# Fourth layer's causal convolution: summed in the PSUM bank of its own input instead of in SBUF

## The chip, the cores and the metric

One core of a Trainium2 chip runs the whole program. The metric is the device time of one execution in microseconds (us). A core has five instruction streams that matter here: TensorE (PE: matmuls and weight loads), VectorE (DVE), ScalarE (ACT), GpSimd (POOL) and SyncE (SP, which issues nearly all DMAs). Each takes its instructions strictly in the order of the program and waits at semaphores.

## The reference

A decoder block of six sublayers over x of shape (4, 512, 256), float32, each followed by a residual sum and a layer norm: a Hyena-like gated convolution, a projection with a mean of the context, a quantised feed-forward layer with a depthwise convolution, a gated causal convolution, a cross attention with 16 heads, and a spectral linear layer. The change is in the fourth:

```python
h = jnp.einsum('bld,df->blf', x, W_in)          # (4, 512, 1024)
a, g = jnp.split(h, 2, axis=-1)                 # 512 channels each
h = a * jax.nn.sigmoid(g)
y = causal depthwise convolution of h, 4 taps, + conv_b
y = jax.nn.silu(y)
return y @ W_out
```

## The kernel before

Four batch elements are worked through in two slots (s = 0, 1) and two rounds (r = 0, 1): slot 0 takes elements 0 and 2, slot 1 elements 1 and 3. Each slot has its own SBUF tiles and four of the eight PSUM banks, one of 128 x 512 fp32 each. Every engine's work is written as a generator for each slot (`batch(s, r)`) which yields after every step; slot 1's is preceded by `prepare()`, which transposes, quantises and centres the weights. `MERGE` holds, for each engine but SP, a string of 0 and 1: the character says from which slot the next step is taken. So the order of the two slots' work on each engine is fixed by hand-out of these strings and by nothing else. In what follows a step of slot 1 is marked by the word slot 1, and the second round is named as such.

PSUM banks go from one use to the next by `TURNS`: bank 0 of a slot serves, in this order, `..., f.0, a.0, a.2, j.0, pT.0, ...`; bank 2 `..., x4.0, a.1, a.3, x5.0, q.0, s.0, ...`; banks 1 and 3 hold `t.0, t.2, j.1` and `t.1, t.3`. `take(name)` on PE waits until the use before has been read (`bank_read`), `side.full(name)` waits until the bank is filled, `read_by` signals the read.

The stages of one element, with the names used below: `x1, u, v, y, o` (first layer), `x2, e` (second), `x3, g.0` to `g.7`, `amax`, `scale`, `f` in eight chunks (feed-forward; the convolution of `g` is ACT's base tap L942 and DVE's two taps L1416 and L1420, the running maximum of its output is L1408, its quantiser L1442 and L1445), `x4`, `t.m` and `a.m` for m = 0 to 3 and `j` in four chunks (fourth layer), `x5`, `q`, eight attention units `s.i`, `pT.i`, `pv.t`, then `oT, k` (fifth), `x6, m` (sixth).

The fourth layer (512 channels are four chunks m of 128 channels x 512 positions):

- PE fills `t.m` and then `a.m`, each by six matmuls (L643), in the order t.0 a.0 t.1 a.1 t.2 a.2 t.3 a.3, and sums `j` over the four chunks (L624).
- ACT writes tanh of `t.m` to `th` (L962). DVE computes (th + 1) * a into `pad` (L1454, called the gate below); this is the last read of the bank of `a.m`, which `a.m+2` may then fill.
- The convolution is spread over three engines. POOL writes tap 3 and the bias to `aconv` (L1115, SBUF); ACT writes tap 0 to a side tile `side4` of two buffers (L969); POOL adds the two (L1120, signal `mid`); DVE adds taps 2 and 1 in place (L1462). ACT applies Silu to `y4` (L974), on which chunk m of `j` waits.

ACT's functions lie in two sets of tables: Exp of the attention (L990) and Silu (L947 in the feed-forward layer, L974 in the fourth) need different ones. Where the order of ACT's steps goes from one to the other, a table load stands ahead of the first step of the other kind; Tanh stands in either set without one.

Other lines the prediction names: the layer norm's shift (L1290), the first maximum after the second layer's norm (L1386), the layer-norm squares (L850), the last output norm (L890), the attention's L752 (`s`), L760 (`pT`), L770 (`pv`), and L608 (`k`, `m` and `e`).

## Time and profile before

| | us |
|---|---|
| median of three runs | 480.55 (479.9 to 480.75) |
| the profiled execution | 482.32 |
| its span, first to last instruction | 480.5 |
| PE / PE weight load busy | 395.3 / 309.4 |
| DVE busy | 323.6 |
| ACT busy | 280.0 |
| POOL busy | 185.0 |

The profiled execution is 1.8 us above the median of the runs, which is also what lies around its span. Busy time of PE counts overlapping, pipelined matmuls, so it is not a measure of PE at its peak. The granted TensorE clock is 0.94 of full over the span. A stretch of the fourth layer stands four times in the trace: slot 0 at about 140 to 167 us, slot 1 at 193 to 215, slot 0 in the second round at 354 to 381, slot 1 in the second round at 404 to 425.

### The profile page before, as it was taken

How to read it: one execution, taken by the hardware profiler on the slowest of the kernel's cores; microseconds unless marked ns; L12 is line 12 of the kernel's file. 1: busy time of each engine (PE TensorE's matmuls, PEld its weight loads, DVE VectorE, ACT ScalarE, POOL GpSimd, SP SyncE). 2: the span in 40 equal slices, each digit the busy share in tenths (PEclk: the TensorE clock that was granted, in tenths of full speed). 3: DMA queues.
4: the chain of work that ended last, by engine and by line, in shares of the span. 5: the costliest groups of instructions: out<-in, count | busy, mean ns of one | idle time of the engine just before them, and what ended most of it. 6: DMA issues, size and time to landing. Idle time of an engine off the chain costs nothing.

```text
span 480.5 us, 6017 instructions
## 1 busy us (share of the span) xinstructions
PE 395.3 (82%) x2048; PEld 309.4 (64%) x2048; DVE 323.6 (67%) x582; ACT 280.0 (58%) x603; POOL 185.0 (38%) x211
## 2 busy tenths in 40 slices
PE   2839898687688878999997899596798688999995
PEld 1617777565476555887775777475586466877884
DVE  3398925998859976573349544898869896646620
ACT  2322353666478456566664369854497647684476
POOL 4241521706544472541224232606446454810032
PEclk9969989898789898999999999978889999999998
DMA  5992010001000000000010000000000000000002
GB/s 147 250 299 87 0 45 1 1 1 44 0 1 0 1 1 0 1 1 1 0 46 0 1 1 18 26 2 1 0 1 0 0 2 1 1 0 1 1 0 89
DMA packets 17373, 12.91 MB, mean 27 GB/s; under 512 B 6759, under 2 KB 16320, under 8 KB 17344
## 3 DMA queue, kind: packets, MB, share of 16 engines
q1 hardware_dynamic: 16880, 12.32, 8.3%
q10 hardware_dynamic: 144, 0.20, 0.7%
q8 instruction: 17, 0.28, 0.2%
q14 instruction: 12, 0.10, 0.1%
q0 software_dynamic: 320, 0.02, 0.1%
HBM read 10.23 MB, written 2.10 MB: 26 GB/s over the span
## 4 chain that ended last, share of the span: by engine, by line
PE 38%; DVE 35%; ACT 12%; issue 6%; POOL 4%; DMA 3%; SPq 1%; POOLq 0%; ACTq 0%; DVEq 0%
PE bank L608 7%; PE bank L643 7%; DVE arena L1445 4%; DVE arena L1362 4%; PE bank L770 4%; PE bank L752 4%; DVE arena L1442 3%; PE bank L590 3%; PE bank L700 3%; DVE colmax L1408 3%; ACT xn L850 3%; PE bank L624 2%; DVE pad L1416 2%; PE bank L760 2%; DVE arena L1462 2%
## 5 line engine op out<-in xcount | busy, mean ns | idle before, releaser
L1037 POOL TENSOR_TENSOR rstd<-vareps,halfneg 128x2 f32<-128x2 f32 x48 | 35.2, 733 | 181.6 <-ACT xn L850 164.8
L1475 DVE TENSOR_REDUCE smax<-bank 128x8 f32<-128x512 f32 x32 | 22.0, 687 | 31.0 <-PE bank L752 30.9
L624 PE MATMUL bank<-W_out_sb,arena 128*128 128x256 f32 x128 | 31.7, 399 | 8.5 <-ACT arena L974 5.2
L990 ACT ACTIVATE arena<-arena 128x512 f32<-128x512 f32 x32 | 20.0, 625 | 25.6 <-DVE arena L1480 25.6
L624 PEld LDWEIGHTS bank<-W_out_sb,arena 128*128 128x128 f32 x128 | 24.4, 196 | 16.0 <-ACT arena L974 8.1
L752 PE MATMUL bank<-kbd,arena 128*128 128x512 f32 x64 | 34.5, 624 | 0.0
L1416 DVE SCALAR_TENSOR_TENSOR pad<-bank,fcs,pad 128x511 f32<-128x511 f32 x32 | 23.8, 745 | 14.6 <-ACT pad L942 14.6
L1462 DVE SCALAR_TENSOR_TENSOR arena<-pad,acs,arena 128x512 f32<-128x512 f32 x32 | 28.9, 906 | 6.4 <-POOL arena L1120 6.0
L770 PEld LDWEIGHTS bank<-vbd,arena 128*128 128x128 f32 x256 | 31.4, 192 | 2.4 <-DVE arena L1489 1.5
L770 PE MATMUL bank<-vbd,arena 128*128 128x34 f32 x256 | 31.4, 269 | 0.8 <-DVE arena L1489 0.7
L942 ACT ACTIVATE pad<-bank,fc,fcs 128x512 f32<-128x512 f32 x32 | 24.9, 778 | 9.1 <-PE bank L700 6.7
L1066 POOL TENSOR_SCALAR arena<-pad,uc 128x512 f32<-128x512 f32 x16 | 16.1, 1007 | 36.1 <-ACT pad L917 36.1
L760 PEld LDWEIGHTS bank<-eye_sb,arena 128*128 128x128 f32 x128 | 15.5, 145 | 20.3 <-ACT arena L994 14.3
L590 PE MATMUL bank<-eye_sb,xn 128*128 128x128 f32 x128 | 22.5, 305 | 6.8 <-POOL xn L1045 3.2
L760 PE MATMUL bank<-eye_sb,arena 128*128 128x128 f32 x128 | 20.3, 282 | 9.3 <-ACT arena L994 8.7
L1362 DVE SCALAR_TENSOR_TENSOR arena<-pad,uc,arena 128x512 f32<-128x512 f32 x24 | 23.8, 1016 | 4.7 <-POOL arena L1066 4.7
L1115 POOL TENSOR_SCALAR arena<-pad,acs,ac 128x512 f32<-128x512 f32 x16 | 18.3, 1143 | 21.6 <-DVE pad L1454 21.6
L700 PE MATMUL bank<-xlo,w1q 128*128 128x512 f32 (+1 forms) x72 | 24.4, 425 | 2.6 <-DVE xlo L1342 2.6
L700 PE MATMUL bank<-xhi,w1q 128*128 128x512 f32 (+1 forms) x72 | 26.6, 456 | 0.0
L1120 POOL TENSOR_TENSOR arena<-arena 128x512 f32<-128x512 f32 x16 | 22.4, 1399 | 9.6 <-ACT arena L969 9.1
L590 PEld LDWEIGHTS bank<-eye_sb,xn 128*128 128x128 f32 x128 | 16.9, 158 | 13.1 <-issue 9.9
L899 ACT ACTIVATE xhi<-bank 128x512 fp32r<-128x512 f32 x24 | 14.3, 595 | 18.0 <-PE bank L590 17.9
(208 smaller groups left out, 1113.1 us busy)
## 6 DMA issues: line engine op xcount, KB each, us to landing
xin<-in_x_dram SPq DMA_DIRECT2D x4, 512.0 KB, 3.7
arena<-in_L_ffn_w_dram SPq DMA_DIRECT2D x2, 1024.0 KB, 8.9
out_dram<-arena SPq DMA_DIRECT2D x8, 256.0 KB, 2.2
pad<-in_L_attn_W_in_dram SPq DMA_DIRECT2D x2, 512.0 KB, 6.3
arena<-in_L_attn_w_in_dram SPq DMA_DIRECT2D x2, 256.0 KB, 4.3
arena<-in_L_xattn_W_dram SPq DMA_DIRECT2D x1, 512.0 KB, 3.9
W_out_sb<-in_L_attn_W_out_dram SPq DMA_DIRECT2D x1, 512.0 KB, 6.2
arena<-in_dft_dram SPq DMA_DIRECT2D x2, 256.0 KB, 5.7
```

The source lines that it names most:

```text
L590: last = pe.transpose(p[:, k * D + t * P:k * D + (t + 1) * P], src[:, 2 * h + t, k * P:(k + 1) * P], ident)
L608: last = pe.matmul(o, lhs[:, k, tt * P:(tt + 1) * P], weights[:, k, :], start=False, stop=k == KD - 1)
L624: last = pe.matmul(p[tt // 2][:, tt % 2 * D:(tt % 2 + 1) * D], lhs[:, k, tt * P:(tt + 1) * P], weights[:, k, :], start=row is None and k = ...
L643: last = pe.matmul(p[:, cols], w[k], buf[:, k, cols], start=n + k + h == 0, stop=n + k == 3 and cols.stop == S, skip_group_check=True)
L700: last = pe.matmul(p[:, cols], w1q[:, k, m * P:(m + 1) * P], buf[:, k, cols], start=part + k == 0, stop=part + k == 2)
L752: fill(f"s.{i}", pe.matmul(p[:], qT[s][:, g, t * P:(t + 1) * P], kbd[s][:, g, :], start=True, stop=True))
L760: last = pe.transpose(p[:, c * P:(c + 1) * P], prob[s][:, n % 2, c * P:(c + 1) * P], ident)
L770: last = pe.matmul(p[:, j * 2 * VW:(j + 1) * 2 * VW], pT[s][:, n % 2, c * P:(c + 1) * P], vbd[:, b, j, :], start=True, stop=True)
L1037: done(pool.tensor_tensor(rstd[s][:, 2 * h:2 * h + 2], vareps[s][:, 2 * h:2 * h + 2], halfneg[:, 0:2], ALU.pow), "rstd", s)
L1362: tapped[e] = st(vec.scalar_tensor_tensor(uconv[s][:, e, :], pad[s][:, e, 2 + tap:2 + tap + S], uc[:, e, tap:tap + 1], uconv[s][:, e, :], ...
L1416: n = st(vec.scalar_tensor_tensor(c[:, 1:S], g[:, 0:S - 1], fcs[:, m, 0:1], c[:, 1:S], ALU.mult, ALU.add))
L1462: ins = vec.scalar_tensor_tensor(c, pad[s][:, j, 1 + tap:1 + tap + S], acs[:, j, tap:tap + 1], c, ALU.mult, ALU.add)
```

## The change

`aconv` in SBUF, the side tile and POOL's two steps per chunk are no longer used by the fourth layer. ACT writes the base (tap 3 and the bias) from `pad` into the PSUM bank of `a.m`; DVE adds taps 2, 1 and 0 in place in that bank; Silu reads the bank, and is its last reader. `j` waits for the bank's read. The four `MERGE` strings are new ones over their whole length (368, 425, 544 and 190 characters; the diff shows their first line).

```diff
@@ PER_BATCH
-    "side": 2 + KI,
-    "part": 2 + KI,
-    "mid": 8,
+    "side": 2,
+    "part": 2,
+    "mid": 4,
+    "gated": KI,
+    "base": KI,
...
-    "y": KI,
@@ MERGE
     "pe":
-        "111000101001010010001111111111110000101011001111001000111011001111000000010111100110010001100000"
+        "001010110110100010001111111010001111010001011011110010011111010110100000000010001110011100110100"
...
@@ tensor
-                yield from project_chunks("j", y4[s], W_out_sb, KI, lambda k: side.wait("y", k + 1))
+                yield from project_chunks("j", y4[s], W_out_sb, KI, lambda k: side.read(f"a.{k}"))
@@ scalar
                         j = m - 1
-                        side.read(f"a.{j}")
-                        if j >= 2:
-                            side.wait("mid", 4 + j - 1)
-                        done(act.activation(side4[s][:, j % 2, :], pad[s][:, j, 1:1 + S], ACT.Copy,
-                                            scale=acs[:, j, 0:1]), "side", s)
+                        side.wait("gated", j + 1)
+                        done(act.activation(side.psum(f"a.{j}")[:], pad[s][:, j, 4:], ACT.Identity,
+                                            bias=ac[:, j, TAPS1:TAPS1 + 1], scale=acs[:, j, 3:4]), "base", s)
                         yield
                     if m >= 2:
                         side.wait("conv", m - 1)
-                        done(act.activation(y4[s][:, m - 2, :], aconv[s][:, m - 2, :], ACT.Silu), "y", s)
+                        read_by(s, f"a.{m - 2}", act.activation(y4[s][:, m - 2, :], side.psum(f"a.{m - 2}")[:], ACT.Silu))
@@ gpsimd
-                pool.wait_ge(taps_ready, 2)
-                for m in range(KI):
-                    side.read(f"a.{m}")
-                    n = len(SIDE_U) + m + 1
-                    done(pool.tensor_scalar(aconv[s][:, m, :], pad[s][:, m, 4:], acs[:, m, 3:4],
-                                            ac[:, m, TAPS1:TAPS1 + 1], ALU.mult, ALU.add), "part", s)
-                    yield
-                    side.wait("part", n)
-                    side.wait("side", n)
-                    done(pool.tensor_tensor(aconv[s][:, m, :], aconv[s][:, m, :], side4[s][:, m % 2, :], ALU.add),
-                         "mid", s)
-                    yield
@@ vector
-                        read_by(s, f"a.{m}", vec.scalar_tensor_tensor(pad[s][:, m, 4:], th[s][:, m, :], 1.0,
-                                                                      p[:], ALU.add, ALU.mult))
+                        done(vec.scalar_tensor_tensor(pad[s][:, m, 4:], th[s][:, m, :], 1.0, p[:], ALU.add, ALU.mult),
+                             "gated", s)
                         yield
                     if m >= 1:
                         j = m - 1
-                        c = aconv[s][:, j, :]
-                        side.wait("mid", 4 + j + 1)
-                        for tap in (2, 1):
+                        c = side.psum(f"a.{j}")[:]
+                        side.wait("base", j + 1)
+                        for tap in (2, 1, 0):
                             ins = vec.scalar_tensor_tensor(c, pad[s][:, j, 1 + tap:1 + tap + S],
                                                            acs[:, j, tap:tap + 1], c, ALU.mult, ALU.add)
-                            if tap == 2:
+                            if tap:
                                 n = st(ins)
```

What the new strings put where, read off by handing out the steps one after the other (all stand in the order of the engine named):

- PE, slot 1 in the second round. Before: `... f5, [slot 0: s.1], f6, f7, [slot 0: pT.0, s.2, pT.1, pv0], x4.0, [s.3, pT.2], x4.1, [pv1, s.4], t.0, a.0, t.1, a.1, t.2, a.2, t.3, [pT.3], a.3, [pv2, s.5], j0, j1, j2, j3, ...`. After: `f7, [slot 0: q.0, q.1, s.0], x4.0, [s.1, pT.0, s.2, pT.1], x4.1, [pv0, s.3], t.0, a.0, [pT.2, pv1, s.4], t.1, a.1, t.2, [pT.3, pv2, s.5, pT.4, pv3, s.6], a.2, t.3, [pT.5, pv4, s.7, pT.6, pv5], a.3, [pT.7, pv6, pv7, oT.0, oT.1], j0 to j3`.
- PE at the end. Before, the last 14 steps are `k.1` of slot 0, `pT.7, pv6, pv7, oT.0` of slot 1, `x6.0` of slot 0, `oT.1, k.0, k.1` of slot 1, `x6.1, m.0` of slot 0, `x6.0` of slot 1, `m.1` of slot 0, then `x6.1, m.0, m.1` of slot 1. After, slot 0's `m.1` is followed by 16 steps of slot 1 alone: `pT.5, pv4, s.7, pT.6, pv5, pT.7, pv6, pv7, oT.0, oT.1, k.0, k.1, x6.0, x6.1, m.0, m.1`.
- ACT, slot 1 (both rounds are alike). Before, its four Silus follow one another with no Exp between them. After: `Silu 0, [exp5, pT4, exp6], tanh 3, [pT5], base 2, Silu 1, [exp7, pT6], base 3, [pT7], Silu 2, Silu 3` (slot 0's steps in brackets).
- DVE in the start. Before, slot 0's second shift of its first layer norm (L1290) stands behind all of `prepare()` but its last step (`fm`); after, it stands behind the taps' scaling and the first `w2q`, ahead of the other three `w2q`, the centring of `W_out` and `wo`, and the evictions of `kT` and `v`.
- PE in slot 0's fourth layer. Before, `g.0` to `g.2` or more of slot 1 stand ahead of `x4.0`; after, `x4.0, x4.1, t.0, a.0, t.1` stand ahead of slot 1's `g.0` in the first round.

## Rows read from the trace of the kernel before

**Rows 1.** The page's busy times, and PE's and DVE's 40 slices (tenths).
```profile
PE 395.3 (82%) x2048; PEld 309.4 (64%) x2048; DVE 323.6 (67%) x582; ACT 280.0 (58%) x603; POOL 185.0 (38%) x211
...
PE   2839898687688878999997899596798688999995
...
DVE  3398925998859976573349544898869896646620
```

**Rows 2.** Windows: stretch, length, PE, PEld, DVE, ACT, POOL busy, clock, DMA.
```profile
144.00:156.00 12.00, 10.48 (x46) 8.25 (x44) 11.18 (x17) 10.45 (x19) 5.10 (x4) 1.00 0.00 0
...
204.00:216.00 12.00, 12.00 (x63) 9.62 (x61) 9.03 (x15) 7.20 (x14) 5.14 (x4) 1.00 0.00 1
...
444.00:456.00 12.00, 12.00 (x86) 10.06 (x84) 7.28 (x14) 5.65 (x10) 0.00 (x0) 1.00 0.00 1
```

**Rows 3.** Instruction groups: line, engine, shapes, count, busy, mean ns, idle before.
```profile
L1462 DVE SCALAR_TENSOR_TENSOR arena<-pad,acs,arena 128x512 f32<-128x512 f32 x32 | 28.9, 906 | 6.4 <-POOL arena L1120 6.0
L942 ACT ACTIVATE pad<-bank,fc,fcs 128x512 f32<-128x512 f32 x32 | 24.9, 778 | 9.1 <-PE bank L700 6.7 <-DVE colmax L1408 2.2
...
L969 ACT ACTIVATE arena<-pad,acs 128x512 f32<-128x512 f32 x16 | 11.4, 715 | 0.5 <-DVE pad L1454 0.2
...
L1454 DVE SCALAR_TENSOR_TENSOR pad<-arena,bank 128x512 f32<-128x512 f32 x16 | 10.9, 681 | 6.4 <-PE bank L643 6.2
```

**Rows 4.** Min/median/max ns of single lines: L1462, L1416, L1408.
```profile
L1462 DVE SCALAR_TENSOR_TENSOR arena<-pad,acs,arena x32: 734/753/1791, 148.9 to 421.3; 128x512 f32<-128x512 f32 x32
...
L1416 DVE SCALAR_TENSOR_TENSOR pad<-bank,fcs,pad x32: 736/749/751, 80.5 to 372.5; 128x511 f32<-128x511 f32 x32
...
L1408 DVE TENSOR_TENSOR colmax<-colmax,pad x24: 674/686/1755, 98.9 to 379.2; 128x512 f32<-128x512 f32 x24
```

**Rows 5.** Slot 0's stretches, DVE busy (count): L1462, then L1408.
```profile
140.00:170.00 30.00, 7.34 (x8) 0.94 0.00 0
...
350.00:382.00 32.00, 8.17 (x8) 0.98 0.00 1
...
140.00:170.00 30.00, 6.54 (x7) 0.94 0.00 0
...
350.00:382.00 32.00, 5.65 (x7) 0.98 0.00 1
```

**Rows 6.** Timeline of DVE, start: two shifts, first maximum, first feed-forward tap.
```profile
54.97 0.15 DVE L1290 SCALAR_TENSOR_TENSOR shift<-total,rstd 128x2 f32<-128x2 f32 x1
...
59.72 0.16 DVE L1290 SCALAR_TENSOR_TENSOR shift<-total,rstd 128x2 f32<-128x2 f32 x1
68.79 0.69 DVE L1386 TENSOR_REDUCE amax<-xn 128x2 f32<-128x512 f32 x1 [8.91 <-ACT xn L890]
...
80.52 0.75 DVE L1416 SCALAR_TENSOR_TENSOR pad<-bank,fcs,pad 128x511 f32<-128x511 f32 x1 [1.87 <-ACT pad L942]
```

**Rows 7.** ACT's table loads: two groups, then the timeline around one.
```profile
L990 ACT ACT_TABLE_LOAD x4 | 5.1, 1283 | 0.1
L974 ACT ACT_TABLE_LOAD x2 | 2.6, 1283 | 0.0
...
422.73 1.28 ACT L990 ACT_TABLE_LOAD   x1
424.02 0.63 ACT L990 ACTIVATE arena<-arena 128x512 f32<-128x512 f32 x1
```

**Rows 8.** The chain that ended last, 404 to 440: start, us, what.
```profile
404.54 7.23 PE bank L643 x36
...
429.76 3.57 PE bank L741 x16
...
437.24 0.86 PE bank L752 x2
438.54 0.81 PE bank L770 x8
```

**Rows 9.** Timeline, end: the last four matmuls of PE.
```profile
474.13 1.03 PE L608 MATMUL bank<-fm,xT 128*128 128x256 f32 x4
```

32 lines of the change are left out of this document (16 added, 16 removed).

## The prediction

> **What bounds the kernel now.** I read the page's slices first, then busy time in 12 us windows, then the chain that ended last, and only then the lines of the fourth layer. The slices show two kinds of stretch that alternate [rows 1]: where PE has a 9 and DVE a 3 to 7, a slot is in its attention and PE sets the pace; where DVE has an 8 or 9, a slot is in its feed-forward layer and DVE sets it. The fourth layer stands in both. Slot 0's meets slot 1's feed-forward layer, and in 144 to 156 DVE is busy for 11.18 of 12 us; slot 1's meets slot 0's attention, and in 204 to 216 PE is busy for all 12 [rows 2]. PE's digits are 9 in every slice from 408 to 468, as in 444 to 456 with 12.00 [rows 1, 2], and its last matmuls start at 474.13, so that about 5.3 us of norm and store follow them (480.5 less 474.13 and 1.03) [rows 9]. POOL is busy for 185.0 us of 480.5 and is nowhere full [rows 1]. So POOL's steps are worth only what they hold up: 6.0 us of DVE's waits in all four stretches, and the taps that they slow down [rows 3].
>
> **The operations, by their price.** Off POOL go 32 steps; nothing waits for the time itself. ACT's side tap (715 ns, SBUF to SBUF, one scale) becomes the base with bias and scale into PSUM. Nearest rows: 715 and, with bias and scale, 778 [rows 3]; at 778 it costs 16 x 0.06 = 1.0 us of ACT more, at 715 nothing. DVE gets 16 more taps. A tap that reads and writes the same bank stands nowhere in the trace. From below it is bounded by the gate, 681 ns with one input in PSUM [rows 3], from above by the tap with one input in PSUM, at most 751 [rows 4]; I take 0.75, so 12.0 us, 3.0 for each stretch. All 48 taps at 0.68 would be 3.4 us less.
>
> Against that stands relief. L1462 takes 734 ns at its fastest and up to 1791; L1408, the same engine with both inputs in SBUF, 674 to 1755; L1416, with one input in PSUM, never leaves 736 to 751 [rows 4]. What is slow is what has two SBUF inputs while POOL works. In slot 0's stretches L1462 lies over 8 x 0.753 by 1.3 and 2.1 us, and L1408 over 7 x 0.686 by 1.7 and 0.9 [rows 4, 5]: 3.0 in each, as much as the added taps cost. DVE's net there is nil. The Trainium skill (SBUF — State Buffer, "Who interferes with whom") says that a DVE instruction with two SBUF inputs contends with a GpSimd instruction that reads SBUF, and one with a single SBUF input does not; the trace agrees. The Trainium skill (VectorE: DVE Perf Modes, on the TRN2 errata) speaks against the change: it prices a PSUM source at 120 fixed cycles against 58; as an estimate by its 0.96 GHz clock that is 65 ns a tap, 3.1 us for 48, where the rows have 745 to 751 for either kind.
>
> **The wait that is added.** The bank of `a.m` is now free only after Silu. `a.2` on PE waits for gate, base, three taps and Silu of chunk 0: 0.68 + 0.78 + 2.25 + 0.63 [rows 3, 4, 7], 4.3 us, where it waited for the gate alone. Behind `a.2` on PE are queued `t.3` and all of the other slot's steps; for these wait DVE's next attention unit and ACT's Exp. The new strings cover this with work of the other slot: between `t.2` and `a.2` of slot 1 they put six attention steps of slot 0, worth 0.81 to 0.86 each but for one short transpose [rows 8], about 4.7 us, so most of the wait is hidden. If the cover is gone, 4.3 us per chunk show on PE, at two chunks a stretch.
>
> **Table loads.** This interleaving has a price of its own. Silus of slot 1 now have Exps of slot 0 between them: Silu 0, exp 5, Silu 1, exp 7, Silu 2, then Exp of slot 1. Counting the change of kind through ACT's whole order gives 8 switches before and 16 after; the trace has 8 loads, of which six are in the two groups shown [rows 7]. Eight more at 1.28 us are 10.3 us of ACT, 5.1 in each of slot 1's stretches. The Activation after a load starts as it ends (422.73 + 1.28, next at 424.02) [rows 7], so a switch costs 1.28. The Trainium skill (ScalarE: Activation LUTs, "What ACT_TABLE_LOAD costs") gives 1283 ns and a drain of 1380 behind it; the first agrees, the second doesn't show here, and by it the eight would be 21 us.
>
> **The sum, by parts of the span.** PE, DVE and ACT get wholly new orders, which move more than the taps do.
> - Start. The second shift stood at 59.72, 4.75 us behind the first, with the first maximum at 68.79 after 8.91 us of idle DVE and the first feed-forward tap at 80.52 [rows 6]. It now stands ahead of that preparation, whose work fills the idle time. Some comes back: preparation stands between the two maxima and a weight copy ahead of ACT's norm. Gain between 0 and 8.9; I take 4.5.
> - Slot 0's stretches. DVE's own work is unchanged (above), but it had 5 and 4 tenths of a slice idle at 132 to 144 and 348 to 360 [rows 1], some 5 us each. Slot 0's fourth layer now starts ahead of slot 1's feed-forward layer and uses about half: -2.5 each, between -4.5 and +1.5.
> - Slot 1's first stretch to the second round. PE's `q` (3.57), two `s` (0.86 each) and a transpose of slot 0 are moved from before to behind slot 1's last `f`, so from where PE had gaps to where it has none: +5.7. Slot 1's `m` and `x6` come ahead of slot 0's `g.0` of the second round: four pieces of 1.03, which overlap a little [rows 9], and two short ones, +4.8. Loads and bank waits leave PE idle for about 3. Of these 13.5 some 5.5 are taken up by gaps that PE had in the slices at 252, 264 and 300 (7, 8 and 5 tenths busy [rows 1]): +8, between +3 and +13.
> - Slot 1's second stretch to the end. `q` and two `s` are again moved into PE's full part, 3.57 + 1.72 = +5.3 [rows 8]. Walking the three engines' orders by these prices through the stretch, PE stands idle before `a.3` and `pT.7` (the loads ahead of Silu 1 and exp 7) and before `oT.1`: +2.7; at the start of slot 1's attention, now nearly alone, +1. At the end slot 1 has 16 PE steps by itself. Their chain is `s.7` 0.86 [rows 8], two DVE passes over the bank, each priced as the gate at 0.68 [rows 3], Exp 0.63 [rows 7], a transpose and a copy (as estimates, half a `pv` and one Exp), `pv` 0.81, then `oT`, `k`, norm, `x6`, `m`: about 19 us from `pT.5` on, for 15 us of PE's work: +4. The last chunk's convolution is shorter, 0.78 + 0.75 in place of POOL's two steps: -1.5. Together +11.5, between +6 and +17. This cover is what the old order had: its last `k` and norms of slot 1 lay beside slot 0's `m`.
>
> -4.5 - 5 + 8 + 11.5 = +10.0. Against the profiled execution's own 482.32 this is 492.3; that execution lies 1.8 above the median of 480.55, so for the median I predict 490.5.
>
> **Rivals.**
> 1. The gains decide. PE's bank waits are all covered, the loads fall into ACT's idle time (it is busy for 58%), the start gives its full 8.9 and slot 0's stretches 9: -8.9 - 9 + 4 + 8 = -6, 474.5. For it: DVE sheds its slow taps just where it is the bound, and PE's gaps before 192 sum to far more. Against it: the solo tail, which no cover shortens.
> 2. The loads decide. Each of the eight stands in the way of an Exp or a Silu for which PE has nothing else. This decides once ACT reaches the load after the other slot's subtraction is done; then the eight cost their 10.3 instead of the 2.7 or so that I count in each of two stretches: +5 to the sum, 495.5, and with the upper ends of the two late parts 502. Against it: many loads begin while taps are still under way. By the Trainium skill's drain (named above) the time would be about 506.
> 3. The taps in PSUM are slower than any row, by 0.3 us or more, because ACT and DVE take turns on a bank: 48 x 0.3, half of it in DVE-bound stretches, +7: 497.5.
> 4. Nothing moves: all is covered and the tail is paid by the start, 480.5.
>
> **Chances.** Forecast (484 to 497) 0.56, rival 1 (below 479.6) 0.22, rival 2 0.10, rival 3 0.05, rival 4 0.05, the rest between. Forecast's own range is 484 to 497; with 8 in 10 it must reach into rival 1: 476 to 500. A difference under 0.2%, about 1 us, can't be told from no change: faster 0.22, same 0.05, slower 0.73.
>
> **What would show it.** 16 table loads, two thirds of the new ones with Exp or Silu directly behind. DVE's taps all within 0.68 to 0.76 and L1408's maximum gone from slot 0's stretches; DVE's busy time at 323.6 + 12 - 7 = 329, POOL's at 185 - 41 = 144. The first feed-forward tap near 76. PE idle in the last 25 us of the span by 9 us instead of 5. I am wrong if slot 0's last `m` is not about 20 us ahead of slot 1's, or if PE in 396 to 430 has no gap before `a.3`: then it is rival 1.

## The result and the profile after

The changed kernel takes 517.8 us in the median of four runs (515.6 to 519.66), the kernel before 480.44 beside it (479.9 to 480.75): 1.0728 times as long, 95% interval 1.068 to 1.0777. That is 37 us slower where the forecast had 10, and outside its range. The profiled execution took 518.37 us, with a span of 516.5 and a mean granted clock of 0.913 instead of 0.940.

The page of the changed kernel, busy times and slices of PE and DVE, to be laid beside [rows 1]:

```profile
PE 408.6 (79%) x2048; PEld 314.7 (61%) x2048; DVE 330.1 (64%) x598; ACT 292.4 (57%) x612; POOL 145.6 (28%) x179
...
PE   4538989676784779899999997668875689998984
...
DVE  3398578878579854762376349985789845843520
```

DVE and POOL have about the busy times that were forecast (329 and 144). What is new stands in the slices (12.9 us each): PE has a 4 at 155 to 168 us and a 5 and 6 at 387 to 413, where DVE has a 9 and then 9 and 8. These are the ends of slot 0's two fourth-layer stretches. In [rows 1] PE has nothing below 6 in the places that answer to them. Windows of the changed kernel: stretch, its length, PE, PEld, DVE, ACT and POOL busy, clock, DMA:

```profile
144.00:156.00 12.00, 9.90 (x42) 7.42 (x40) 10.19 (x16) 8.11 (x15) 0.00 (x0) 1.00 0.00 0
...
204.00:216.00 12.00, 11.63 (x61) 8.21 (x61) 8.08 (x13) 7.70 (x11) 0.00 (x0) 1.00 0.01 2
...
384.00:396.00 12.00, 4.06 (x15) 2.69 (x15) 11.82 (x19) 8.40 (x15) 0.00 (x0) 0.87 0.00 0
...
444.00:456.00 12.00, 10.72 (x68) 8.64 (x67) 10.26 (x18) 10.29 (x15) 0.00 (x0) 0.93 0.00 0
...
491.50:516.50 25.00, 15.60 (x95) 12.13 (x94) 4.03 (x8) 12.96 (x36) 4.42 (x7) 0.98 0.12 43
```

The three windows of [rows 2] look harmless (by 444 us they hold other work than before): the forecast read where the old kernel was full, and there little is lost. The loss is in the fourth line, in slot 0's second fourth-layer stretch: PE is busy for 4 of 12 us while DVE has 11.8. The last line is the last 25 us of the span: PE idle for 9.4, as forecast.

Groups of the changed kernel that answer to [rows 3], with the matmuls that fill `t` and `a`; columns as in [rows 3]:

```profile
L1449 DVE SCALAR_TENSOR_TENSOR bank<-pad,acs,bank 128x512 f32<-128x512 f32 x48 | 36.0, 751 | 0.8
L644 PE MATMUL bank<-xhi,W_in_top 128*128 128x512 f32 (+1 forms) x72 | 23.4, 417 | 5.8 <-ACT arena L973 5.8
L968 ACT ACTIVATE bank<-pad,ac,acs 128x512 f32<-128x512 f32 x16 | 12.4, 777 | 0.1
L1441 DVE SCALAR_TENSOR_TENSOR pad<-arena,bank 128x512 f32<-128x512 f32 x16 | 10.9, 682 | 9.5 <-PE bank L644 6.5 <-ACT arena L963 2.9
```

Minimum, median and maximum of the in-place tap, the feed-forward tap and, in slot 0's first stretch alone, the running maximum, to be laid beside [rows 4]:

```profile
L1449 DVE SCALAR_TENSOR_TENSOR bank<-pad,acs,bank x48: 745/750/757, 146.9 to 455.7; 128x512 f32<-128x512 f32 x48
...
L1403 DVE SCALAR_TENSOR_TENSOR pad<-bank,fcs,pad x32: 737/745/750, 76.0 to 393.7; 128x511 f32<-128x511 f32 x32
...
L1395 DVE TENSOR_TENSOR colmax<-colmax,pad x6: 680/682/692, 159.8 to 170.8; 128x512 f32<-128x512 f32 x6
```

So each price per instruction held: tap 751 ns (0.75 taken), base 777 (0.778), gate 682 (0.68), and in slot 0's stretch the slow running maxima are gone (last row: six of them, 692 ns at most). PE's wait for Silu (L973) ahead of `a.2` and `a.3`, which is the wait that the forecast counted, is 5.8 us in the whole span. There is one more wait that it left out. Bank 0 goes on from `a.2` to `j.0`, so the first chunk of `j` now waits for Silu 2 and no longer for the gate alone. In slot 0's first stretch PE starts `j` right after Silu 2's end (164.51 and 0.58):

```profile
164.51 0.58 ACT L973 ACTIVATE arena<-bank 128x512 f32<-128x512 f32 x1
...
165.19 6.51 PE L625 MATMUL bank<-W_out_sb,arena 128*128 128x256 f32 x16 [6.14 <-issue]
```

The view names no releaser here and prints `issue`; the bank's turn and the times of the two rows tell it. With 5.20 us ahead of `j0` in slot 0's second stretch this makes 11.3 us of idle PE, and in e4, which has the same orders without the held bank, PE isn't idle there at all. Nothing that the forecast priced by the piece explains 37 us. The question for the runs was therefore where the rest is: in the operations, in the held bank, in the table loads, or in the new orders, and in which part of them.

### The profile page after: what moved, and what is told of

Read it like the earlier page. It is cut to its first block, busy times and chain, and to the rows that moved or that the text cites. A ratio compares the mean times of both kernels' runs of the same rounds, so it can differ in the third digit from the quotient of the medians.

```text
span 516.5 us, 5982 instructions
## 1 busy us (share of the span) xinstructions
PE 408.6 (79%) x2048; PEld 314.7 (61%) x2048; DVE 330.1 (64%) x598; ACT 292.4 (57%) x612; POOL 145.6 (28%) x179
## 4 chain that ended last, share of the span: by engine, by line
PE 48%; DVE 24%; ACT 15%; issue 6%; DMA 3%; POOL 2%; SPq 0%; POOLq 0%; ACTq 0%; DVEq 0%
PE bank L644 10%; PE bank L625 9%; PE bank L609 6%; PE bank L771 4%; PE bank L591 4%; PE bank L753 4%; ACT xn L851 4%; DVE arena L1432 3%; DVE arena L1429 3%; PE bank L761 2%; PE bank L701 2%; PE bank L675 2%; DVE arena L1349 2%; DVE bank L1449 2%; DMA colmax<-hrow 2%
## 5 line engine op out<-in xcount | busy, mean ns | idle before, releaser
L1462 DVE TENSOR_REDUCE smax<-bank 128x8 f32<-128x512 f32 x32 | 22.1, 690 | 42.0 <-PE bank L753 41.9
L1104 POOL TENSOR_TENSOR arena<-arena,colmax 128x512 f32<-128x512 f32 x16 | 23.3, 1474 | 82.1 <-ACT colmax L955 82.1
L625 PE MATMUL bank<-W_out_sb,arena 128*128 128x256 f32 x128 | 35.8, 444 | 11.3 <-issue 11.3
L625 PEld LDWEIGHTS bank<-W_out_sb,arena 128*128 128x128 f32 x128 | 28.6, 229 | 17.0 <-issue 12.1
L1449 DVE SCALAR_TENSOR_TENSOR bank<-pad,acs,bank 128x512 f32<-128x512 f32 x48 | 36.0, 751 | 0.8
L625 PE MATMUL bank<-w2q,arena 128*128 128x256 bf16 x128 | 23.0, 334 | 13.3 <-DVE arena L1432 13.3
L591 PE MATMUL bank<-eye_sb,xn 128*128 128x128 f32 x128 | 24.2, 319 | 10.9 <-POOL xn L1047 5.1
L851 ACT ACTIVATE xn<-res,eps_bias 128x256 f32<-128x256 f32 x32 | 15.9, 497 | 29.1 <-DVE res L1303 29.1
L948 ACT ACTIVATE arena<-pad 128x512 f32<-128x512 f32 x32 | 20.1, 629 | 18.5 <-DVE pad L1407 18.5
L644 PE MATMUL bank<-xhi,W_in_top 128*128 128x512 f32 (+1 forms) x72 | 23.4, 417 | 5.8 <-ACT arena L973 5.8
L625 PEld LDWEIGHTS bank<-w2q,arena 128*128 128x128 bf16 x128 | 14.0, 118 | 21.1 <-DVE arena L1432 11.1
L1303 DVE TENSOR_TENSOR res<-bank,xn 128x512 f32<-128x512 f32 x16 | 10.9, 689 | 24.2 <-PE bank L609 12.2
L1065 POOL TENSOR_SCALAR arena<-pad,uc 128x512 f32<-128x512 f32 x16 | 16.2, 1015 | 32.8 <-ACT pad L918 32.8
L761 PEld LDWEIGHTS bank<-eye_sb,arena 128*128 128x128 f32 x128 | 15.4, 144 | 16.4 <-ACT arena L993 7.8
```

Of the source, the lines that this page charges most:

```text
L591: last = pe.transpose(p[:, k * D + t * P:k * D + (t + 1) * P], src[:, 2 * h + t, k * P:(k + 1) * P], ident)
L625: last = pe.matmul(p[tt // 2][:, tt % 2 * D:(tt % 2 + 1) * D], lhs[:, k, tt * P:(tt + 1) * P], weights[:, k, :], start=row is None and k = ...
L644: last = pe.matmul(p[:, cols], w[k], buf[:, k, cols], start=n + k + h == 0, stop=n + k == 3 and cols.stop == S, skip_group_check=True)
L761: last = pe.transpose(p[:, c * P:(c + 1) * P], prob[s][:, n % 2, c * P:(c + 1) * P], ident)
L851: ins = act.activation(to[:, t, :], tile(t), ACT.Square, bias=bias(t), scale=D ** -0.5, accum_out=vareps[s][:, t:t + 1])
L1449: ins = vec.scalar_tensor_tensor(c, pad[s][:, j, 1 + tap:1 + tap + S], acs[:, j, tap:tap + 1], c, ALU.mult, ALU.add)
```

## The experiments

Times are medians, and ratios are to the kernel before on the same chip, which had a median of 480.4 to 483.4 there. Where times of different chips are set side by side, the ratio times 480.5 is used. "Old orders" are the four `MERGE` strings of the kernel before, without the steps that POOL no longer has and with a third tap per chunk on DVE; "new orders" are those of the change.

### Operations, bank and orders apart: e1 to e4

e1 has all changed operations with the old orders (in the second round one Silu of slot 0 stands one place earlier on ACT, since slot 1's feed-forward would else wait for it in a circle). e2 has the old operations with the new orders. e3 and e4 have a middle form, ACT's base and DVE's three taps as in the change but summed in SBUF, so that the gate stays the bank's last reader:

```diff
-                        done(act.activation(side.psum(f"a.{j}")[:], pad[s][:, j, 4:], ACT.Identity,
+                        done(act.activation(aconv[s][:, j, :], pad[s][:, j, 4:], ACT.Identity,
...
-                        done(vec.scalar_tensor_tensor(pad[s][:, m, 4:], th[s][:, m, :], 1.0, p[:], ALU.add, ALU.mult),
-                             "gated", s)
+                        read_by(s, f"a.{m}", vec.scalar_tensor_tensor(pad[s][:, m, 4:], th[s][:, m, :], 1.0, p[:],
+                                                                      ALU.add, ALU.mult))
...
-                        c = side.psum(f"a.{j}")[:]
+                        c = aconv[s][:, j, :]
```

> The changed operations (base and all taps in the bank of a.m, the bank free after Silu) in the engines' old orders: each added tap stands right behind tap 1, POOL's two steps are dropped from its order, and in the second round slot 0's Silu 0 stands ahead of slot 1's gmid 7, without which PE, ACT and DVE would wait for one another. Theory A, the new orders are the loss (after stands 36 us behind before although every operation costs what was forecast): then the old orders give before's time plus the net price of the operations, 478 to 488 us, with 8 table loads instead of 17. Theory B, the bank that is held until Silu is the loss, and the new orders were laid around it: in the old orders PE meets the bare wait for a.2 and a.3 behind the convolution of chunk 0 and 1, 0.68 + 0.78 + 2.25 + 0.63 = 4.3 us each, two a stretch, four stretches, 34 us, and in the stretches where DVE is full the wait is longer still: 510 to 530 us. My forecast's own account (loads, solo tail and moved steps, 10 us in sum, none of them in this kernel) would have 480 to 485.

> The operations of before (POOL's base and add, two taps in SBUF, bank of a.m free at the gate) in the new orders of PE, ACT and DVE; the added tap is left out, ACT's side tap stands where the base stands, POOL's base and add stand ahead of its steps of the fourth norm. Theory A (the new orders are the loss): 508 to 520 us, as after. Theory B (the bank is the loss): the orders alone cost what they move, the table loads and the later start of slot 1, 485 to 498 us. By the account of my forecast: the loads, the moved steps and the tail without the bank waits, about 488 to 492 us.

> The same split of work as the change (ACT the base with bias and scale, DVE three taps, POOL nothing), but base and sum stand in SBUF, so that the bank of a.m is free at the gate as before; the old orders. It differs from the kernel with the bank in the old orders by the bank alone. Theory A: 476 to 486 us, no better than the bank in the old orders. Theory B: 476 to 486 us, 25 us or more below the bank in the old orders. If POOL's relief is worth what the forecast says (3 us in each of slot 0's stretches against 3 us of added taps), it lies within 3 us of before; the taps should then stand at 0.74 to 0.76 us without the slow instances, up to 1.79, of before.

> Base and sum in SBUF as in the kernel before this one, bank free at the gate, but the orders of after. It differs from after by the wait for the bank alone. Theory A: the wait for the bank is covered by the new orders, so taking it away changes little, 508 to 518 us. Theory B: the wait is most of the loss, 485 to 500 us. PE's waits for Silu ahead of a.2 and a.3 (5.8 us on the matmuls, 9.0 on the weight loads in after) must go in either case; what they release is the question.

| | old orders | new orders |
|---|---|---|
| old operations (POOL) | 480.44 (before) | e2 522.8, ratio 1.0811 [1.0744, 1.0877] |
| base and three taps in SBUF | e3 484.82, 1.0019 [0.9971, 1.0068] | e4 514.33, 1.0642 [1.0583, 1.0702] |
| the same in the bank | e1 535.01, 1.1082 [1.1014, 1.115] | after 517.8, 1.0728 [1.068, 1.0777] |

Three readings. The operations alone change nothing that can be measured (e3). Holding the bank costs 50 us in the old orders (e3 to e1) and only 3.5 in the new (e4 to after; their intervals overlap a little). And the new orders, which take the bank's wait away, cost 30 us by themselves (e3 to e4), 40 with the old operations. The change trades a wait of 50 us for orders that cost 30.

How the bank makes its 50 us is seen in e1. PE's timeline at slot 0's first stretch: start, us, what, and in brackets the idle time before it and who ended it.

```profile
149.24 0.62 PE L700 MATMUL bank<-xlo,w1q 128*128 128x512 f32 x2
154.59 1.22 PE L643 MATMUL bank<-xhi,W_in_top 128*128 128x512 f32 x2 [4.72 <-ACT arena L972]
155.60 1.05 PE L643 MATMUL bank<-xhi,W_in_lo 128*128 128x512 f32 x2
...
162.66 1.22 PE L643 MATMUL bank<-xhi,W_in_top 128*128 128x512 f32 x2 [2.91 <-ACT arena L972]
...
169.37 1.10 PE L624 MATMUL bank<-W_out_sb,arena 128*128 128x256 f32 x2 [3.78 <-issue]
```

The same piece of e3, where `a.2` and `a.3` follow without a gap:

```profile
147.84 0.62 PE L643 MATMUL bank<-xhi,W_in_top 128*128 128x512 f32 x2
...
154.34 2.03 PE L624 MATMUL bank<-W_out_sb,arena 128*128 128x256 f32 x4 [2.22 <-DVE pad L1440]
```

`a.2` waits 4.72 us for Silu 0, `a.3` 2.91 for Silu 1, and `j` 3.78 where it waits 2.22 in e3; it starts 0.1 us after the end of Silu 2, as in the changed kernel. The forecast's price of an uncovered chunk, 4.3, is right for the first. What it missed is behind the gap: the pair of matmuls that took 0.62 takes 1.22 and 1.05. Windows of e1's PE: stretch, length, PE busy (count), granted clock, DMA:

```profile
140.00:150.00 10.00, 9.81 (x47) 1.00 0.00 0
150.00:154.50 4.50, 0.00 (x0) 0.77 0.00 2
154.50:159.00 4.50, 4.41 (x10) 0.50 0.00 0
```

PE was idle for 4.7 us, and then worked at the lower of its two levels (0.50 of full, 1.2 GHz) for 4.4 us. By the starts of the same steps in e3 and e1, slot 0's first stretch is 10.9 us longer from `t.0` to `j3`, slot 1's first 14.7, slot 0's second 14.3 and slot 1's second 12.2: 52 us. Two chunks at 4.3 would be 8.6 each. The group of these matmuls in e1, over the whole span:

```profile
L643 PE MATMUL bank<-xhi,W_in_top 128*128 128x512 f32 (+1 forms) x72 | 26.2, 460 | 26.7 <-ACT arena L972 26.7
```

In e3 the same group has no idle time and 381 ns a matmul. So of 52 us some 27 are the wait for `a.2` and `a.3`. Ahead of `j0` PE is idle for another 13.4 us in the four stretches, each time until Silu 2 has ended, where in e3 it is idle for 7.8 at all of `j`. The rest goes with the slower matmuls and with what waits behind PE: DVE's gate waits 38.6 us for PE's `a` in e1 and 6.3 in e3, and in that time DVE, which works in order, does nothing of the other slot either.

### Which part of the new orders costs: e5 to e8

All four have the operations of e3 and the new orders up to a cut, the old ones after it. The cuts lie at slot 0's first `f7` and slot 1's `e` (e5), at slot 0's first `j3` and slot 1's `f7` (e6), at the end of slot 0's first round and slot 1's first `j3` (e7), and at slot 0's second `j3` and slot 1's second `f7` (e8). e4 is the whole. As an example, PE's order at the end of slot 0's first stretch, e5 (old) and e6 (new); * marks slot 1:

```diff
- *g.6 *g.7 a.2 t.3 a.3 j0 j1 j2 j3 *amax *scale x5.0 x5.1 q.0 *f0 q.1 *f1 *f2 s.0 *f3
+ a.2 t.3 *g.5 *g.6 a.3 *g.7 j0 j1 *amax *scale j2 *f0 j3 *f1 *f2 ... *f7 x5.0 x5.1 q.0 q.1 s.0
```

> One of four kernels that take the new orders up to a point and the old ones from there; base and sum in SBUF as in the two kernels before, which stand at 484.8 us (old orders) and 514.3 (new). Here only the start is new: slot 0 up to the last f of its first feed-forward layer, slot 1 up to its quantised second layer. My forecast's term for it: -4.5 us, between -8.9 and 0, so 480 (476 to 485). The rival account, read off the two traces, goes by slot 1, on which the end hangs: slot 1's first transposes start at 80.29 in after instead of 75.98, so the start costs 4.3 us: 489.

> New orders up to the end of slot 0's first fourth layer and slot 1's first feed-forward layer, old ones from there. Forecast's terms so far: -4.5 - 2.5 = -7.0, so 478 (474 to 486). The account by the traces: slot 0's last j ends 11.9 us later in after, its attention starts 15.5 us later, while slot 1's last f ends 5.8 later; the old orders behind it want slot 0's attention beside slot 1's fourth layer, so most of it is paid: 492 to 500.

> New orders up to slot 0's second layer of the second round and slot 1's last m of the first, old ones from there. Forecast's terms so far: -7.0 + 8 = +1.0, so 486 (480 to 492). The account by the traces: slot 1's first transposes of the second round start 9.8 us later in after, slot 0's g.0 17.9 later; less the 3.5 that the bank itself costs in the new orders: 492 to 500.

> New orders up to the end of slot 0's second fourth layer and slot 1's second feed-forward layer; only the last stretch (slot 1's fourth layer beside slot 0's attention, and the tail) is old. Forecast's terms so far: +1.0 - 2.5 = -1.5, so 483 (478 to 492), and the rest, 11.5 (6 to 17), comes in the last stretch. The account by the traces: slot 1's t.0 starts 24.4 us later in after, less 3.5: 503 to 508, and some 10 us are left for the last stretch. So both say the same of the last stretch, and differ by 20 us on what is ahead of it.

| part | run that adds it | median, ratio | step, us | forecast |
|---|---|---|---|---|
| the operations, in SBUF | e3 | 484.82, 1.0019 | +0.9 | 0 |
| start | e5 | 486.45, 1.0066 [1.0037, 1.0096] | +2.3 | -4.5 |
| slot 0's first stretch | e6 | 493.47, 1.0214 [1.0155, 1.0272] | +7.1 | -2.5 |
| slot 1's first stretch to the second round | e7 | 493.89, 1.0226 [1.0172, 1.028] | +0.6 | +8 |
| slot 0's second stretch | e8 | 506.29, 1.0453 [1.0372, 1.0534] | +10.9 | -2.5 |
| slot 1's second stretch to the end | e4 | 514.33, 1.0642 [1.0583, 1.0702] | +9.1 | +11.5 |
| the bank | after | 517.8, 1.0728 [1.068, 1.0777] | +4.1 | in the others |

A step is the difference of two ratios times 480.5, and with intervals of 0.3 to 0.8% on each it is good to some 3 to 5 us. The sum is 35.0. Slot 0's two stretches hold 18 of it; the forecast had them as a gain of 5.

A step also depends on the order behind the cut. Slot 1's first `t.0` starts 9.6 us later in e6 than in e5, but only 1.8 later in e7, where the new order stands behind the same stretch; in the second round it starts 14.0 us later in e8 than in e7, and 7.5 later in e4. So the ladder doesn't settle how the 7.7 us of e6 and e7 divide between the two parts, nor how the 20.0 of e8 and e4 do. Taken in pairs the forecast had +5.5 and +9.

What happens there, windows of e5 (slot 0's first stretch in the old order):

```profile
160.00:170.00 10.00, 9.01 (x30) 6.84 (x29) 9.05 (x14) 3.88 (x8) 0.00 (x0) 0.66 0.00 0
```

and of e6 (in the new order):

```profile
160.00:170.00 10.00, 0.16 (x1) 0.00 (x0) 9.75 (x16) 6.67 (x12) 0.00 (x0) 0.71 0.00 1
...
170.00:180.00 10.00, 7.98 (x31) 6.24 (x32) 7.50 (x10) 1.11 (x2) 5.10 (x4) 0.61 0.01 2
```

In the old order PE works for 9.0 of these 10 us, on slot 0's `j`, while DVE does slot 1's maxima. In the new order PE is idle for 9.8 of 10 us. By the starts of the steps, slot 0's `t.0` is 6.9 us earlier in e6 than in e5, but `j3` is 9.9 later and `s.0` 10.8 later. The forecast hoped that the early `t.0` would fill idle time of DVE ahead of the stretch. DVE's windows of e5 and then e6 (stretch, length, busy, clock, DMA) show that it doesn't; slot 1's `g.0` has moved back by 9.8 us instead (130.7 to 140.5):

```profile
126.00:150.00 24.00, 17.23 (x38) 0.86 0.00 1
```

```profile
126.00:150.00 24.00, 16.12 (x37) 0.86 0.00 1
```

At the other end of the stretch, taps 1 and 0 of chunk 3 now stand on DVE behind slot 1's last maxima and `amax`, and the residual sums of `j` behind five quantiser steps; on ACT Silu 3 and slot 0's norm stand behind slot 1's last `abs` and its `scale` copy; on PE `j2` stands behind slot 1's `amax` and `scale`. So `j` ends after slot 1's whole maximum instead of beside it. In e4's waits (engine, what waits for whom: us, times, longest) the same is one row:

```profile
PE bank L709 <- DVE colmax L1395: 24.9, 4, 10.6
```

The transposes of slot 1's maxima wait 24.9 us for DVE, and all that is queued on PE behind them waits too, slot 0's `j2` and `j3` first. In the kernel before, PE waits 2.8 us in all for these maxima. In the changed kernel it is 4.4: there PE has spent the time already, ahead of `j0`, waiting for Silu 2. Its first `j3` starts at 177.56, that of e4 at 178.99, so in this stretch the bank's wait lies inside the hole that the orders make, which fits the small step of 4.1 us for the bank. What is lost afterwards is seen at slot 0's `q` in PE's timeline of e5:

```profile
174.63 3.14 PE L741 MATMUL bank<-xT,wq_sb 128*128 128x256 f32 x8
```

and of e6:

```profile
187.93 3.69 PE L741 MATMUL bank<-xT,wq_sb 128*128 128x256 f32 x16 [0.34 <-ACT xT L842]
```

`q` starts 13 us later. Slot 1's second `x4` transpose, which stands behind `q` on PE in both kernels, starts at 201.05 in e6 and 191.41 in e5, 9.6 later, and all that follows is late with it: by e6's end it is still 7.8.

The second round repeats this. e7 (old order there) and then e8 (new):

```profile
384.00:396.00 12.00, 7.33 (x36) 5.32 (x34) 10.20 (x19) 7.51 (x19) 2.59 (x4) 1.00 0.00 1
```

```profile
384.00:396.00 12.00, 1.99 (x10) 1.38 (x8) 11.89 (x19) 7.68 (x13) 0.00 (x0) 0.77 0.00 1
396.00:408.00 12.00, 10.68 (x43) 8.76 (x44) 9.40 (x13) 1.27 (x3) 5.77 (x4) 0.66 0.01 1
```

PE 2.0 of 12 us, then at a granted clock of 0.66 for the next 12. From e7 to e8 `j3` comes 15.2 us later, the second transpose of `x5` 16.2, slot 1's second of `x4` 13.9 and its last `m` 13.8. Engines that used to work at the same time on two slots now take turns.

### The table loads: e9

The changed kernel with Tanh in place of the fourth layer's Silu (so the output is another one), which needs no change of table:

```diff
-                        read_by(s, f"a.{m - 2}", act.activation(y4[s][:, m - 2, :], side.psum(f"a.{m - 2}")[:], ACT.Silu))
+                        read_by(s, f"a.{m - 2}", act.activation(y4[s][:, m - 2, :], side.psum(f"a.{m - 2}")[:], ACT.Tanh))
```

> After with one word changed: the fourth layer's 16 Silus are Tanhs (its result is another one, the work the same), which stand in the table of Exp as in that of Silu, so ACT switches 5 times in place of 17. Priced by the row of a load (1.28 us) the 12 are 15.4 us of ACT. My forecast had some 2.7 us of the loads' time on the path in the second of slot 1's stretches and about 3, with the bank waits, in the first: by it 512 to 514 us from 517.8. The rival of my forecast that the loads decide: each in the way of an Exp or a Silu, 502 to 507. If the loads are all in ACT's idle time: 517.

ACT's table loads of the changed kernel (the two largest groups of five):

```profile
L989 ACT ACT_TABLE_LOAD x8 | 10.3, 1283 | 0.1
L973 ACT ACT_TABLE_LOAD x6 | 7.7, 1283 | 0.1
```

In e9 five are left in all. Twelve loads fewer, 15.4 us of ACT, change 517.8 to 516.0; the ratios 1.0728 and 1.0676 have intervals that overlap, and their difference is 2.5 us. Rival 2 falls: loads are cheap where ACT has idle time. Nor does a drain show behind a load. ACT's timeline of the changed kernel around two of them:

```profile
440.21 1.28 ACT L973 ACT_TABLE_LOAD   x1
441.50 0.60 ACT L973 ACTIVATE arena<-bank 128x512 f32<-128x512 f32 x1
442.11 1.28 ACT L989 ACT_TABLE_LOAD   x1
443.41 0.63 ACT L989 ACTIVATE arena<-arena 128x512 f32<-128x512 f32 x1
```

### Which half of slot 0's stretch: e13, e14, e15

e13 is e5 with the new orders of slot 0's first stretch up to chunk 2's gate, e14 is e5 with them from there on. e15 is e6 with chunk 3 moved forward: its taps ahead of slot 1's last maxima on DVE, Silu 3 earlier on ACT, `j2`, `j3` and `x5` ahead of slot 1's `f` on PE:

```diff
  DVE
- TAP3.2 *gA6 *gB6 *rmax4 *gA7 *gB7 *rmax5 TAP3.1 *rmax6 *rmax7 *amax TAP3.0
+ TAP3.2 TAP3.1 TAP3.0 *gA6 *gB6 *rmax4 *gA7 *gB7 *rmax5 *rmax6 *rmax7 *amax
  PE
- j0 j1 *amax *scale j2 *f0 j3 *f1 *f2 *f3 *f4 *f5 *f6 *f7 x5.0 x5.1
+ j0 j1 j2 j3 *amax *scale *f0 x5.0 x5.1 q.0 q.1 *f1 *f2 *f3 *f4 *f5 *f6 *f7
```

> Slot 0's first stretch cost 7 us between the kernel with the new start (486.5) and the one that is new to the end of the stretch (493.5), both with base and sum in SBUF. Here the new orders end in the middle of it: slot 0 at a.2, gate 2 and Silu 0, slot 1 at g.5; old orders from there. So slot 0's fourth layer still starts 7 us early and slot 1's g.0 10 us late. If the early start of slot 0's fourth layer is the loss (it pushes slot 1's feed-forward layer back, and DVE, the bound there, stands idle ahead of it), this kernel has most of it: 491 to 494 us. If the loss lies in the second half (chunk 3's taps, Silu 3 and the sums of j behind slot 1's maxima and rounding), it has little of it: 485 to 489. My forecast, a gain of 2.5 us for the early start: 482 to 485.

> The complement: new start, the first half of slot 0's stretch in the old orders, the second half (from slot 0's a.2, gate 2 and Silu 0 and slot 1's g.5 on, up to j) in the new, old from there. If the second half is the loss: 491 to 496 us. If the early start is: 486 to 489.

> The kernel that is new to the end of slot 0's stretch (493.5 us) with one thing mended: chunk 3's taps 1 and 0 stand right behind its tap 2, Silu 3 ahead of slot 1's hid 6, j2 and j3 ahead of slot 1's amax on PE, j's two sums ahead of slot 1's hs0 on DVE, and x5 and q right behind slot 1's f0. If it is this queueing behind slot 1's maxima and rounding that costs the 7 us, slot 0's attention starts some 10 us earlier and the time is 486 to 489. If DVE's work is what bounds both slots here, the same work in another order pushes slot 1 back by as much as it brings slot 0 forward: 491 to 496.

e13 took 489.13 us (1.0124 [1.0064, 1.0184]), e14 494.96 (1.0221 [1.0141, 1.0301]), e15 496.69 (1.028 [1.0215, 1.0345]). Against e5 that is +2.8, +7.4 and +10.3 us, against +7.1 for e6. By the medians the second half alone gives all of e6's loss. In e14's window of 160 to 170 us PE is busy for 0.09 us and DVE for 9.55, which is e6's hole. In e15 part of it is filled, and another opens behind it:

```profile
160.00:170.00 10.00, 5.76 (x18) 4.14 (x16) 9.79 (x15) 6.16 (x11) 0.00 (x0) 0.83 0.00 1
170.00:180.00 10.00, 2.32 (x12) 1.26 (x12) 8.18 (x13) 3.90 (x12) 4.20 (x3) 0.74 0.00 0
```

The move that should have mended the stretch made nothing better. `j3` starts 10.2 us earlier than in e6, but `x5` at 183.8, only 2.8 earlier, and 11.3 later than in e5. Two things that e15 left as they were stand between. On ACT slot 0's squares (`sq4`) still come behind slot 1's last `abs` and `scale`, and start at 175.62. On POOL, whose order e15 doesn't touch, slot 0's `rstd` stands behind four quantiser steps of slot 1 (L1103), where in e5 it stands ahead of them. From the timeline of e15:

```profile
175.80 6.26 POOL L1103 TENSOR_TENSOR arena<-arena,colmax 128x512 f32<-128x512 f32 x4 [35.60 <-ACT colmax L954]
...
182.02 0.87 POOL L1035 TENSOR_TENSOR rstd<-vareps,halfneg 128x2 f32<-128x2 f32 x1
...
183.77 1.08 PE L590 MATMUL bank<-eye_sb,xn 128*128 128x128 f32 x4 [4.75 <-POOL xn L1046]
```

The squares are done at 177.7; the rest is POOL. Slot 1's `f` now waits behind `x5` on PE, and its `f3` is 8.6 us later than in e6. One engine's string can't be mended alone. The medians and e14's hole put the loss in the late half, though the intervals of e13 and e14 overlap. That chunk 3's taps are its cause is not shown, and e15 doesn't refute it, since POOL's order stood in the way.

### Orders laid anew: e10 to e12, e16 to e18

If the new orders lose, are there others by which the change pays? In these six runs the orders are chosen by a walk through the engines' queues with the durations of the traces, keeping the swaps that shorten the walk. e10 has the operations in the bank, e11 in SBUF, e12 on POOL. All the strings differ from those of before, at the start too. In e16 to e18 the start is kept as it was, and the walk averages over several levels of PE's clock and counts POOL's slowing of DVE in. As an example of what is moved, slot 0's first stretch in e3 (old) and e16 (new), on PE, DVE and ACT:

```diff
- t.0 a.0 *g.5 t.1 a.1 t.2 *g.6 *g.7 a.2 t.3 a.3
+ t.0 a.0 t.1 a.1 t.2 a.2 *g.6 *g.7 t.3 a.3
- GATE3 TAP2.2 TAP2.1 TAP2.0 *rmax5 TAP3.2 TAP3.1 TAP3.0 *rmax6 *rmax7 j0 j1
+ GATE3 TAP2.2 TAP2.1 TAP2.0 TAP3.2 TAP3.1 TAP3.0 *rmax5 *rmax6 j0 *rmax7 j1
- BASE3 SILU2 *abs6 *abs7 SILU3 sq4.0 sq4.1
+ BASE3 SILU2 SILU3 *abs6 *abs7 sq4.0 sq4.1
```

> The changed operations, with the bank, in orders planned anew from the old ones: steps of one slot moved past the other's, one run at a time, wherever a walk through all engines' orders with the durations of the traces came out shorter. It asks how much of after's 37 us is the choice of its orders and how much is bound to the bank. By that walk it should lie 18 us below after, 500 us (495 to 506). If the bank sets the loss whatever the order, it cannot come near 485; if the orders of after are merely bad, it should.

> The same planning for the operations with base and sum in SBUF (bank free at the gate, nothing on POOL), which stood at 484.8 in the old orders. By the walk some 10 us below that: 475 us (470 to 480), which would be below both kernels. If the old orders leave nothing to gain, 482 to 486.

> The control for the kernel before this one: before's own operations, with orders planned anew in the same way and for as long. By the walk 11 us below before, less what POOL's steps hold up: 472 to 478 us. If it ends level with the SBUF kernel, taking the base and the add off POOL is worth nothing and the gain is the planning; if it ends 3 us or more above, the relief of POOL is worth that.

> The new operations with the convolution in SBUF (as e3), in orders of PE, ACT, DVE and POOL planned a third way: the start as in the kernel before up to the first feed-forward taps, and behind it orders that a walk with the durations of the traces likes best on the mean of several clock levels, POOL's slowing of DVE counted in. The walk gives 464 where it gives 478 for e3's orders. Earlier planned orders came out 18 to 28 us above what was expected of them, about 9 of these in the start, which is kept here. Theory one (the order is the lever, and the start was what spoilt the earlier ones): 466 to 478. Theory two (orders laid by such a walk lose what they promise, and the old order is near the best that this walk can find): 480 to 492.

> The control for e16: the operations of the kernel before, POOL's two steps per chunk included, in orders planned in the same way with the same kept start. The walk gives 469.5 where it gives 482.6 for the kernel before. If what the new operations are worth shows only once the orders are free, this lies 4 to 6 us above e16. If the operations are worth nothing, it lies within 2 us of e16. In the one theory of the orders 470 to 480, in the other 482 to 494.

> The operations of the changed kernel, in the bank, in orders planned in the same way from the old ones with the same kept start. The walk gives 496 where it gives some 508 for the bank operations at best in the old style of order. If the loss is bound to the bank that is held from the gate to Silu, whatever the order: 496 to 520, some 30 us above e16. If the loss came from the two sets of orders that were tried: 480 to 490, near e16.

| operations | orders all new | orders new, start kept |
|---|---|---|
| POOL | e12 507.93, 1.051 [1.045, 1.0571] | e17 485.55, 1.006 [1.003, 1.009] |
| in SBUF | e11 492.12, 1.0181 [1.0106, 1.0255] | e16 477.41, 0.9918 [0.9875, 0.9961] |
| in the bank | e10 535.75, 1.1085 [1.1032, 1.1139] | e18 521.08, 1.0793 [1.0738, 1.0848] |

The first three came out 17 to 36 us above what was expected. In the start they lost some us at once: slot 0's first-layer `y` begins 7.3 us later in e11 than in e3 (42.62 for 35.32). In 24 to 36 us the DMA engines are busy for 0.99 of the time in e12 as in the kernel before, but move 198 instead of 298 GB/s; which transfer is late stays open, and in e10, with 297 GB/s there, the `y` is late too. The second three keep the old start. e16 beats the kernel before by 0.8% (interval 0.4 to 1.25%), and its control e17, the old operations with orders laid in the same way, does not. The two differ by 1.4%, 6.8 us, where the walk had 5.5 between them. That the new division of work between ACT, DVE and POOL is worth this much isn't shown: each of the two has its own orders, and the walk's own times for them (464 and 469.5) were 13 and 16 us too low, so part of the 6.8 may be the luck of the orders. In the old orders the same division was worth nothing (e3). But e18, the bank form laid in the same way, is at 1.0793, 42 us above e16. PE's timeline of e18, in slot 0's first stretch, shows the wait of e1 once more:

```profile
148.72 1.22 PE L643 MATMUL bank<-xhi,W_in_top 128*128 128x512 f32 x2 [3.47 <-ACT arena L972]
...
155.38 1.22 PE L643 MATMUL bank<-xhi,W_in_top 128*128 128x512 f32 x2 [2.35 <-ACT arena L972]
...
162.10 8.67 PE L624 MATMUL bank<-W_out_sb,arena 128*128 128x256 f32 x32 [3.79 <-issue]
```

With four sets of orders the bank form stands at 535.0, 535.75, 521.1 and 517.8 us: in e1 and e18 its wait is open, and in the changed kernel it is covered by orders that cost nearly as much. The SBUF form has 484.8, 492.1, 477.4 and 514.3. No order was found in which the bank form comes within 7% of the kernel before; that none exists isn't shown. PE's slices in e16, the fastest kernel here:

```profile
PE   2729888687697798999987899596698698999995
```

This is nearly the row of [rows 1], with no 4 or 5 inside slot 0's fourth layer. Its span is 478.2, 3.5 us less than e3's, and slot 1's first `x4` is already 3.8 us earlier: nothing is won behind that. Of all these kernels e16 is the fastest: it takes the fourth layer's steps off POOL, and leaves the bank free at the gate.

## Why the prediction was wrong, point by point

- **Direction and prices.** Slower was right (0.73). Every price of a single operation held: the tap in place at 0.751 (0.75), the base at 0.777 (0.778), the table loads at 1.28 each (17 of them, nine more than before and not eight), DVE busy 330.1 (329), POOL 145.6 (144), the slow running maxima gone from slot 0's stretches. "DVE's net there is nil" holds within e3's interval, -0.3 to +0.7%: the operations cost 0.9 us. Rival 3 (slow taps in PSUM, 497.5) falls with the 751 ns.
- **Start, -4.5: failed.** It measured +2.3 (e5), good to some 3 us, so a gain of 4.5 is excluded and no change is not. What was forecast for slot 0's first steps came true: in DVE's timeline of the changed kernel, to be laid beside [rows 6], the first maximum is at 61.77 instead of 68.79 and the first feed-forward tap at 75.97 instead of 80.52.

```profile
61.77 0.69 DVE L1373 TENSOR_REDUCE amax<-xn 128x2 f32<-128x512 f32 x1 [4.72 <-ACT xn L891]
...
75.97 0.75 DVE L1403 SCALAR_TENSOR_TENSOR pad<-bank,fcs,pad 128x511 f32<-128x511 f32 x1 [1.55 <-ACT pad L943]
```

  But the preparation that was moved back belongs to slot 1's stream, and slot 1's first `x1` starts at 80.19 instead of 75.98, 4.2 later. Slot 1 ends the kernel. Nor does slot 0 keep its gain: in e5 its `g.0` starts 2.3 us earlier than in e3, but its `f7` 1.9 later and its `t.0` 4.1 later; which step takes the gain back is open. The forecast asked what slot 0 gains at its first taps and not who waits for the steps that give way.
- **Slot 0's stretches, -2.5 each: failed, and this is the step that made the miss.** They measured +7.1 and +10.9, by the ladder 23 of the 25 us between the forecast's +10 and the +35 (in pairs with the parts behind them, which don't depend on these two cuts: +7.7 for +5.5 and +20.0 for +9). The forecast took the idle tenths of DVE ahead of the stretch as the thing to win. `t.0` came 6.9 us earlier, but the idle time wasn't won: from 126 to 150 us DVE is busy for 16.1 us in e6 and 17.2 in e5, as slot 1's `g.0` moved back by 9.8. And the forecast never walked the other end of the stretch, where the new strings put slot 0's chunk 3, `j`, norm and `q` behind slot 1's maximum and scale, with PE idle for 9.8 of 10 us in e6. Its bounds, -4.5 to +1.5, held no mechanism for a loss, since only DVE's own work was counted and not who waits for it.
- **The added wait, 4.3 us a chunk, "most of the wait is hidden": held for `a.2` and `a.3` of the changed kernel, incomplete, and misread.** PE waits 5.8 us for Silu there in all, and the bank costs 4.1 us (e4 to after), although two of the six steps of cover are short transposes and not one. The wait of `j`'s first chunk for Silu 2 was left out. It makes 11.3 us of idle PE in the changed kernel, in holes in which e4 waits for slot 1's maxima instead. Uncovered it is 50 us (e1) where two chunks a stretch at 4.3 would give 34: the first wait is right (4.72 measured), but behind it PE works at half its clock, and `j` waits once more. The real error is to have read the cover as free. It is the cover that costs 30 us.
- **Slot 1's first stretch, +8: by the ladder over-priced by 7.4.** `q`, two `s` and slot 1's `m` were counted at their full time on PE. It measured +0.6 (e7), good to some 4 us, on top of e6, whose own step already holds a delay of slot 1 that e7 doesn't have. With the stretch ahead it is +7.7 for +5.5, so the term itself may be less wrong than it looks.
- **Slot 1's second stretch to the end, +11.5: held within the noise.** e4 less e8 is 9.1, good to some 5 us. One term in it didn't show: the solo tail. From the start of slot 1's `x5` to that of its last `m` it is 45.4 us before and 41.7 after. The 9 us of idle PE in the last 25 and slot 0's last `m` 20.4 us ahead of slot 1's came as forecast, so these signs don't separate a long tail from one that is only less crowded.
- **Rivals.** Rival 1 (the gains decide) named the right places, start and slot 0's stretches, with the wrong sign. Rival 2 falls with e9. For the Trainium skill's drain of 1380 behind a load (ScalarE: Activation LUTs, "What ACT_TABLE_LOAD costs") the rows show an Activation 1.29 and 1.30 us after the load's start, so none, and the runs show twelve loads worth 2.5 us, good to some 4. Missing was the rival that came: orders made to cover the bank undo the overlap of PE and DVE in slot 0's stretches, with holes of some 10 us each.

## What to carry to other kernels

When an in-place sum makes a PSUM bank live longer, price the order that covers it as well as the wait, and follow the bank through all its later turns: lay the short form (here the sum in SBUF, 749 ns a tap against 751) in both orders, and see which of the two pays. In a kernel where two slots share in-order engines, walk each moved step on all engines to the last slot's end. A step that starts 7 us earlier is worth nothing if the other end of its stretch falls behind the other slot's reduction, and the sum is set by the slot that ends last.
